# Rows 0-49 and 64-113 of TensorE's array for successive instances in turn, and the shift rows sent from ScalarE's queue

**Trace summary.** The page is one execution under the profiler, slowest core; times in us unless marked ns, Lnnn a source line. Parts: engine busy times, 40 slices in busy tenths (PEclk is TensorE's granted clock), DMA queues, the critical chain, the costliest instruction groups (busy, mean ns, idle before and its releaser), DMA issues.

```text
span 941.5 us, 25099 instructions
## 1 busy us (share of the span) xinstructions
PE 854.9 (91%) x7652; PEld 506.5 (54%) x7652; DVE 721.6 (77%) x1865; ACT 633.5 (67%) x1384; POOL 263.9 (28%) x412
## 2 busy tenths in 40 slices
PE   3687599999999999999999999999999997878995
PEld 2343255555555556555556555555555553534885
DVE  7684688878888878888887878787978785753666
ACT  2167277777778777777777777777777765647652
POOL 5102423232324232323233333323222122100233
PEclk9999799999999999999999999999999999989999
DMA  5423543534253433434343342534344223220011
GB/s 151 89 36 110 110 76 74 81 69 83 53 90 62 86 66 78 75 68 83 69 73 79 68 85 51 92 58 77 63 83 73 53 53 68 51 36 3 12 39 40
DMA packets 56533, 65.17 MB, mean 69 GB/s; under 512 B 5723, under 2 KB 50396, under 8 KB 51868
## 3 DMA queue, kind: packets, MB, share of 16 engines
q1 hardware_dynamic: 56482, 64.52, 36.2%
HBM read 42.69 MB, written 20.97 MB: 68 GB/s over the span
## 4 chain that ended last, share of the span: by engine, by line
PE 67%; DMA 14%; DVE 6%; issue 6%; ACT 3%; POOL 2%; DVEq 1%; SPq 1%; POOLq 0%; ACTq 0%
PE e_ps L729 18%; PE o_ps L747 18%; PE s_ps L719 15%; DMA qs<-shiftrow 10%; PE miscX L645 3%; PE miscY L670 3%; DMA ks<-part_scratch 3%; PE miscX L710 2%; DVE rowmax L1060 2%; PE miscY L657 2%; PE miscY L676 2%; PE miscX L701 1%; ACT probs L846 1%; DMA part_scratch<-parts 1%; PE o_ps L803 1%
## 5 line engine op out<-in xcount | busy, mean ns | idle before, releaser
L1060 DVE TENSOR_REDUCE rowmax<-s_ps 128x2 f32<-128x512 f32 x768 | 515.0, 685 | 155.9 <-PE s_ps L719 149.9
L846 ACT ACTIVATE probs<-e_ps 128x512 f32<-128x512 f32 x768 | 445.2, 597 | 193.6 <-PE e_ps L729 188.5
L719 PE MATMUL s_ps<-ks,qs 126*128 126x256 bf16 x1536 | 301.2, 278 | 31.8 <-DMA ks<-part_scratch 23.8
L729 PE MATMUL e_ps<-qs,ks 128*128 128x256 bf16 x1536 | 298.6, 276 | 15.2 <-DMA qs<-shiftrow 10.6
L747 PE MATMUL o_ps<-probs,vext 128*32 128x256 f32 x3072 | 246.1, 392 | 0.1
L729 PEld LDWEIGHTS e_ps<-qs,ks 128*128 128x128 bf16 x1536 | 118.4, 98 | 156.6 <-ACT probs L846 83.3
L719 PEld LDWEIGHTS s_ps<-ks,qs 126*128 126x128 bf16 x1536 | 148.7, 99 | 65.3 <-DVE rowmax L1060 20.8
L747 PEld LDWEIGHTS o_ps<-probs,vext 128*32 128x32 f32 x3072 | 60.6, 108 | 82.1 <-issue 77.1
L355 POOL TENSOR_TENSOR rest<-qk,parts 128x512 f32<-128x512 f32 x46 | 54.0, 1175 | 135.7 <-ACT parts L879 135.7
L363 POOL TENSOR_TENSOR parts<-rest,parts 128x512 bf16<-128x512 f32 x46 | 53.3, 1159 | 3.7
L531 POOL TENSOR_SCALAR var_epsa<-mva 128x2 f32<-128x2 f32 x16 | 3.5, 220 | 152.2 <-DVE mva L1111 152.2
(11 more groups left out here) (127 smaller groups left out, 860.3 us busy)
## 6 DMA issues: line engine op xcount, KB each, us to landing
part_scratch<-parts SPq DMA_DIRECT2D x48, 384.0 KB, 2.6
qs<-part_scratch SPq DMA_DIRECT2D x48, 192.0 KB
ks<-part_scratch SPq DMA_DIRECT2D x48, 192.0 KB
qs<-part_scratch SPq DMA_DIRECT2D x48, 128.0 KB
ks<-part_scratch SPq DMA_DIRECT2D x48, 128.0 KB
qs<-part_scratch SPq DMA_DIRECT2D x48, 64.0 KB
ks<-part_scratch SPq DMA_DIRECT2D x48, 64.0 KB
out<-result SPq DMA_DIRECT2D x16, 128.0 KB, 1.8
```

The source lines that it names most:

```text
L719: last = pe.matmul(s_ps[h % 2][:, q * T:(q + 1) * T], qs[r][0:SHIFT, h, q * 128:(q + 1) * 128], ks[r][0:SHIFT, h, :], start=True, stop=True)
L729: last = pe.matmul(e_ps[h % 2][:, q * T:(q + 1) * T], ks[r][:, h, q * 128:(q + 1) * 128], qs[r][:, h, :], start=True, stop=True)
L846: act.activation(probs[:, h, :], e_ps[h % 2][:, :], ACT.Exp).then_inc(e_done, 1)
L1060: dve.tensor_reduce(rowmax[:, h // HALF, :, h % HALF:h % HALF + 1], s_ps[h % 2][:, :].rearrange("p (q n) -> p q n", q=QT), AX_X, ALU.max). ...
```

**Starting point.**

- time, median of 3 (lowest to highest): 947.49 us (943.04 to 948.96)
- the profiled execution's own time: 943.48 us
- its span in the profile: 941.5 us
- mean granted TensorE clock: 0.986
- PE busy: 854.9 us (91%)
- DVE busy: 721.6 us (77%)
- ACT busy: 633.5 us (67%)
- POOL busy: 263.9 us (28%)
- share of the chain that ended last: PE, DMA, DVE: 67%, 14%, 6%

**Task.**

```python
# outer attention, 16 instances
energy = einsum('bqhd,bkhd->bhqk', q, k)
attn = softmax(energy / sqrt(D), axis=-1)
out = einsum('bhqk,bkhd->bqhd', attn, v)
x = x + layernorm(out)
# inner layer: m = 2 attentions, 32 instances
scores = einsum('mbhtk,mbhsk->mbhts', q, kk) / sqrt(KD)
ctx = einsum('mbhts,mbhsk->mbthk', softmax(scores, axis=-1), v)
x = x + einsum('btd,bm->btd', mha_out, mha_probs)
...
h = gelu(einsum('btd,bkdf->bktf', n2, fw1[topk_i]))
```

**Patch.** The stack of 48 rows stands on partitions 0-47 or 64-111, alternately from one instance to the next, with its two shift rows right behind it (48-49 or 112-113). The two products contract over 48 and 50 rows in place of 126 and 128, and their matmuls are issued in turn (one of each, twice). The loop's body holds two steps, since the half depends on the step's parity. The zeroing of `qs` and `ks` goes; rows of ones are sent to both halves. The transfer of the shift rows is issued by ScalarE, one head after it copied them; the stacking transfers wait for the instance six before, not three. The lists of work of the other slots get `send_shift` in the same way as the one shown.

```diff
 VW, VSTEP, ODD = 32, 36, 16
 HEAD_ORDER = [half + 2 * g + odd for half in (0, HALF) for odd in range(2) for g in range(4)]
-SHIFT = 126
+STACK = 48
+HALF_ROWS = 64
 
 RUNS = ((0, 1), (1, 2), (3, 3))
 
 KINDS = ("A", "B0", "B1")
 TAIL_STEP = 13
 LOOP_STEPS = (1, 11)
+UNROLL = 2
 
 
 INSTANCES = [("A", 0), ("A", 1), ("A", 2)]
...
+class LoopStep:
+
+
+    def __init__(self, k, odd):
+        self.k, self.odd = k, odd
+
+    def __add__(self, n):
+        return self.k + n
+
+    def __rmul__(self, n):
+        return n * self.k
+
+
 def known(k):
     return isinstance(k, int)
 
...
+def row_base(kind, k, off):
+
+    if known(k):
+        return HALF_ROWS * (PLACE[(kind, k + off)] % 2)
+    return HALF_ROWS * ((3 * (k.odd + off) + {"A": -4, "B0": 3, "B1": 4}[kind]) % 2)
 
 
 def turn3(kind, k, off):
...
     for k in range(LOOP_STEPS[0]):
         step(k)
-    with eng.Fori(*LOOP_STEPS) as k:
-        step(k)
+    first, end = LOOP_STEPS
+    with eng.Fori(0, (end - first) // UNROLL) as g:
+        for n in range(UNROLL):
+            step(LoopStep(UNROLL * g + (first + n), (first + n) % 2))
     for k in range(LOOP_STEPS[1], TAIL_STEP):
         step(k)
 
...
             def ones_rows(i):
 
-                sp.dma_start(ks[i][SHIFT:SHIFT + 2, :, :], onerow[:, :].rearrange("p (h n) -> p h n", h=H)).then_inc(ones_in, 16)
-
-            def shift_rows(k, kind, off, half):
-
-                i = place(kind, k, off)
-                wait(sp, shift_out, 2 * i + half + 1)
-                sp.dma_start(qs[ring3(kind, k, off)][SHIFT:SHIFT + 2, half * HALF:(half + 1) * HALF, :],
-                             shiftrow[:, half, :]).then_inc(shift_in[half], 16)
+                for base in (0, HALF_ROWS):
+                    sp.dma_start(ks[i][base + STACK:base + STACK + 2, :, :],
+                                 onerow[:, :].rearrange("p (h n) -> p h n", h=H)).then_inc(ones_in, 16)
 
             def store_parts(k, kind, off):
                 i, r = place(kind, k, off), ring3(kind, k, off)
...
                 i, r = place(kind, k, off), ring3(kind, k, off)
                 wait(sp, parts_out[r], 16 * (turn3(kind, k, off) + 1))
                 alone(sp, passed["sp"])
-                wait(sp, e_ready, 16 * (i - 2))
+                wait(sp, e_ready, 16 * (i - 5))
+                base = row_base(kind, k, off)
                 for c, n in RUNS:
                     for dst, first in ((qs, 0), (ks, 6 - n)):
-                        sp.dma_start(dst[r][KD * c:KD * (c + n), :, :],
+                        sp.dma_start(dst[r][base + KD * c:base + KD * (c + n), :, :],
                                      scratch[r, first:first + n].rearrange("c d h n -> (c d) h n")).then_inc(stacked[r], 16)
 
...
+                bring = NEXT.get(slot[0])
+                if bring and real(k, bring[1]):
+                    store_parts(k, *bring)
+                    stack_heads(k, *bring)
 
...
             for b in range(2):
                 store_parts(0, "A", b)
-                sp.wait_ge(zeroed, 2 * b + 2)
                 stack_heads(0, "A", b)
             sp.wait_ge(onerow_set, 1)
-            sp.wait_ge(zeroed, 6)
             for i in range(3):
                 ones_rows(i)
-            shift_rows(0, "A", 0, 0)
             store_parts(0, "A", 2)
-            shift_rows(0, "A", 0, 1)
             stack_heads(0, "A", 2)
-            shift_rows(0, "A", 1, 0)
-            shift_rows(0, "A", 1, 1)
-            shift_rows(0, "A", 2, 0)
-            shift_rows(0, "A", 2, 1)
...
-            def scores(k, kind, off, h):
-                i, r = place(kind, k, off), ring3(kind, k, off)
-                if h == 0:
-                    pe.wait_ge(stacked[r], 96 * (turn3(kind, k, off) + 1))
-                wait(pe, s_max, 16 * i + h - 1)
-                for q in range(QT):
-                    last = pe.matmul(s_ps[h % 2][:, q * T:(q + 1) * T], qs[r][0:SHIFT, h, q * 128:(q + 1) * 128],
-                                     ks[r][0:SHIFT, h, :], start=True, stop=True)
-                last.then_inc(s_ready, 1)
-
-            def shifted_scores(k, kind, off, h):
-                i, r = place(kind, k, off), ring3(kind, k, off)
-                if h % HALF == 0:
-                    pe.wait_ge(shift_in[h // HALF], 16 * (i + 1))
-                wait(pe, e_done, 16 * i + h - 1)
-                for q in range(QT):
-                    last = pe.matmul(e_ps[h % 2][:, q * T:(q + 1) * T], ks[r][:, h, q * 128:(q + 1) * 128],
-                                     qs[r][:, h, :], start=True, stop=True)
-                last.then_inc(e_ready, 1)
+            def scores(k, kind, off, h, q):
+                i, r, base = place(kind, k, off), ring3(kind, k, off), row_base(kind, k, off)
+                if q == 0:
+                    if h == 0:
+                        pe.wait_ge(stacked[r], 96 * (turn3(kind, k, off) + 1))
+                    wait(pe, s_max, 16 * i + h - 1)
+                last = pe.matmul(s_ps[h % 2][:, q * T:(q + 1) * T], qs[r][base:base + STACK, h, q * 128:(q + 1) * 128],
+                                 ks[r][base:base + STACK, h, :], start=True, stop=True)
+                if q == QT - 1:
+                    last.then_inc(s_ready, 1)
+
+            def shifted_scores(k, kind, off, h, q):
+                i, r, base = place(kind, k, off), ring3(kind, k, off), row_base(kind, k, off)
+                if q == 0:
+                    if h % HALF == 0:
+                        pe.wait_ge(shift_in[h // HALF], 16 * (i + 1))
+                    wait(pe, e_done, 16 * i + h - 1)
+                last = pe.matmul(e_ps[h % 2][:, q * T:(q + 1) * T], ks[r][base:base + STACK + 2, h, q * 128:(q + 1) * 128],
+                                 qs[r][base:base + STACK + 2, h, :], start=True, stop=True)
+                if q == QT - 1:
+                    last.then_inc(e_ready, 1)
 
             def probs_v(k, kind, off, quad, q):
 
...
             def run_slot(k, name, attend, maxima, last):
                 for h in heads_of(attend, maxima, last):
-                    if attend and real(k, attend[1]):
-                        shifted_scores(k, *attend, h)
-                    if maxima and real(k, maxima[1]):
-                        scores(k, *maxima, h)
+                    for q in range(QT):
+                        if attend and real(k, attend[1]):
+                            shifted_scores(k, *attend, h, q)
+                        if maxima and real(k, maxima[1]):
+                            scores(k, *maxima, h, q)
...
+            def send_shift(k, kind, off, half):
+                i = place(kind, k, off)
+                top = row_base(kind, k, off) + STACK
+                act.wait_ge(shift_out, 2 * i + half + 1)
+                act.dma_start(qs[ring3(kind, k, off)][top:top + 2, half * HALF:(half + 1) * HALF, :],
+                              shiftrow[:, half, :]).then_inc(shift_in[half], 16)
+
...
-                "B0": [(2, save_shift, "B0", 0, 1), (5, save_heads, "A", 2, 1), (10, save_v, "A", 3),
-                       (11, save_shift, "B1", 0, 0), (11, save_heads, "B0", 0, 0), (12, route_exp, 1)],
-                "B1": [(2, save_shift, "B1", 0, 1), (2, save_heads, "B0", 0, 1), (5, save_qk, "B1", 1, 0),
+                "B0": [(2, save_shift, "B0", 0, 1), (3, send_shift, "B0", 0, 1), (5, save_heads, "A", 2, 1), (10, save_v, "A", 3),
+                       (11, save_shift, "B1", 0, 0), (12, send_shift, "B1", 0, 0), (11, save_heads, "B0", 0, 0), (12, route_exp, 1)],
...
-            def clear(stack):
-                dve.memset(stack[:, :, :].bitcast(U32), 0).then_inc(zeroed, 1)
-
             for b in range(3):
-                if b == 0:
-                    clear(qs[b])
-                norm_x(0, b, 0)
-                norm_x(0, b, 1)
-                if b > 0:
-                    clear(qs[b])
-                norm_x(0, b, 2)
+                for part in range(3):
+                    norm_x(0, b, part)
                 if b == 1:
                     for n in range(3):
                         split_parts(0, "A", 0, n)
-                clear(ks[b])
```

More of the change, by code:

```diff
@@ L272, in sandwich_kernel @@
         passed = {e: sem(f"passed_{e}") for e in ("dve", "pool", "sp")}
-        zeroed = sem("zeroed")
         ones_in = sem("ones_in")
@@ L416, in run_slot @@
             def run_slot(k, slot):
-                name, attend, maxima, _last = slot
-                bring = NEXT.get(name)
-                if attend and real(k, attend[1]):
-                    shift_rows(k, *attend, 1)
-                if name in ("A", "B1"):
-                    if maxima and real(k, maxima[1]):
[L423 to L438, removed]
+                bring = NEXT.get(slot[0])
+                if bring and real(k, bring[1]):
+                    store_parts(k, *bring)
+                    stack_heads(k, *bring)
             NEXT = {"B0": ("B0", 1), "B1": ("B1", 1), "A": ("A", 4), "first B0": ("B0", 1), "first B1": ("B1", 1),
@@ L467, in _ @@
```

(43 more changed lines are left out.)

**Estimate beforehand.** TensorE was taken to bound the kernel where the change acts, with VectorE the next limit. 947 us less 66 and 4 (a few us for the dropped zeroing) gave 877 us, between 835 and 925.

**Outcome.** The edit cost 7.1% of the run time.

The changed kernel takes 1,014.78 us (median of 4, 1,007.41 to 1,020.34) against 947.38 us: 1.0715 times the time before, 95% interval 1.0637 to 1.0792. It is slower by 67 us.

A forecast was written before the change was run, and what follows sets the result against it.

The forecast's parts named there:

- TensorE bounds the kernel: Where the change acts, TensorE is busy for 236.09 of 240 us in the steady stretch, VectorE 199.15, ScalarE 182.78.
- the halves overlap, 0.22 us a head: A head's two score products run side by side on opposite row halves; full overlap over 736 heads gives 162 us.
- VectorE becomes the limit at about 91% busy: VectorE as next limit allows 9% off the roughly 780 us of paired work, near 68 us.
- Changes of the array's division give back 80 us: Whole-array jobs between heads cause some 550 more changes of division at an estimated 0.15 us, 80 us back.
- count as even: Shift rows from ScalarE's queue: shorter TensorE waits (12.9 and 8.3 us) against up to 60 us of ScalarE issues.
- the halves don't overlap: Strongest slower case: nothing saved, new division changes paid, 947 and 80, about 1,025 us; slower by over 1% 0.08.

**Why the prediction was wrong.**

The prediction was 877 us, 70 us faster; measured was 1,015 us, 67 us slower. The two products did run side by side. The gain was outweighed by two costs that the sum put at nothing. The first is the loop: it had to become two steps long, and at each of its four jumps back all engines now stop together, for up to 8.3 us, with a slower TensorE clock behind it. That alone, put into the kernel before, makes 983 us of 944 (ratio 1.041), and taking the loop out of the changed kernel brings 1,015 down to 972 us (1.0304): 4 of the 7 per cent.

The second is the transfer of the shift rows. TensorE now waits for it, its clock falls to the lower level (0.50, 1.2 GHz) behind the waits, and it returns late because the products use few rows of the array. Without the loop, leaving out these transfers takes the kernel from 972 to 901 us: 72 us, of which the kernel before also paid some, with its shorter waits. With both left out the changed kernel takes 901 us, 114 us less than with them and 44 us less than the kernel before: they are what made it slower. Point by point:

- **TensorE bounds the kernel, and the halves overlap, 0.22 us a head: right.** At the upper clock the two products start 0.01 us apart, and from the first to the last start of a head's four matmuls it is 0.12 us in place of 0.34.
- **VectorE becomes the limit at about 91% busy, near 68 us to gain (the sum took 66): near in the steady stretch, not over the whole.** With the loop written out and the shift transfers left out, VectorE was 89% busy in the steady stretch and the rate 8% up, but the kernel took 900.6 us, 44 us less than before. VectorE was a limit beside others: it still waited 68.7 us in 600 for TensorE. The figure is without the transfers, so it is a bound and not a version.
- **Changes of the array's division give back 80 us: right in kind, the size too high.** A column-tiled group on its own takes 0.77 us from score product to score product before and after, so the 0.41 us that a weight load waits behind it is no such price. But an fp32 transpose or projection over the whole array between two score products takes 0.24 to 0.29 us longer than before, and 0.10 to 0.23 us longer where it shares the gap with a column-tiled group. It does so with every instance on one half as well, and with each half filled up to 64 rows, but not with all products on one array of 128 rows. Over the 186 gaps of 160 to 400 us that is 18 us, near 60 us over 780 us, an estimate. (With every instance on one half, 40 us at full clock ran 9.0 matmul records per us against 9.3 before, which would be less, some 25 us; it is a short sample.)
- **A term was missing: the loop.** The diff shows the body doubled, and the sum had no price for it; it cost 39 to 42 us. The queues that load instructions moved 72 and 67 packets, before 28 and 23; with the doubled loop alone 71 and 68. So a body of one step was not loaded anew at each round and one of two steps is. Written out, the kernel moved 60 and 46 and had no such stop, so neither loading nor jumping costs that much alone: a jump to a body that has to be loaded again does. The Trainium skill, Runtime: NRT & Kernel Launch, Instruction fetch mechanics, says that a taken jump whose target is not in the engine's small instruction window forces a fetch before execution goes on; the packets and the stops at the jumps agree.
- **The shift rows "count as even": wrong.** ScalarE's queue as such was a gain: with it, on one array of 128 rows and in the same long loop, the kernel took 977.7 us against 983.1 without, and the two sums of waits for the shift rows fell from 17.0 and 12.8 to 4.3 and 5.2 us. But with the halves at work the slots around the transfer got shorter and the transfer hardly did: in the chain that ended last (160 to 760 us) it takes 4.0 to 6.3 us, before 4.4 to 6.1. For instance, TensorE was ready for the rows 4.7 us after their issue before (issued at 395.0, ready at 399.7 us) and 2.5 us after it now (458.9 and 461.5). TensorE's longest wait for it rose from 1.4 to 4.4 us, and the two sums of waits, from 12.9 and 8.3 to 26.9 and 24.7 us. That ScalarE issues the transfer up to 1.7 us after its copy is not the reason: before the waits of 2 us and more it was issued within 0.05 us. Without loop and transfers 900.6 us, with the transfers 972.4: 72 us.
- **The clock was taken as given: wrong, and it makes small stops dear.** At a mean clock of 0.876 over 1,018.6 us, TensorE stood at the lower level for about 253 us (twice 0.124 of the span), before for about 26. In slices that lie mostly at it TensorE got through 63 to 68 matmul records in 10 us, at the upper level some 100. The longest such stretch, 61 us from about 76 us on, lies in the first slots. Contraction over 48 and 50 rows in place of 126 and 128 is the reason that it returns late: with all instances on rows 0-49 the kernel took 1,275 to 1,453 us, the clock at 0.50 for 440 us in a row under a TensorE that was busy for 431.73 of them; filled up to 128 rows with zeros, it took 978 us at a clock of 0.963. In the changed kernel itself, zeros up to 64 rows in each half took 1,015 down to 995 us and the clock from 0.876 to 0.911.

The strongest way to the slower side was named as "the halves don't overlap". They did. The kernel got slower by what the overlap needed (a parity, hence a longer loop), by a transfer that the shorter slots no longer hid, and by what it took away (the zero rows).

Not tried: how the 72 us divide between the waits themselves and the slower clock behind them; what the same transfers cost the kernel before; and the written-out kernel with padded halves. The low clock in the first slots, where some have one product on one half, fits the same reading (from 80 to 140 us it is 0.52 in the changed kernel, 0.73 with each half filled up to 64 rows, 0.89 before), but was not isolated.

**What to carry to other kernels.**

Before a change that shortens the steady work, list what it needs elsewhere: a loop body that doubles can be a cost of its own. It shows in waits with no releaser on all engines at once, with more packets on the instruction queues; the packets alone say little, as the written-out kernel has them too, without the stops. Rows of zeros in a contraction are not free weight to be shed where TensorE's clock matters: after halving the rows, look at the granted clock before looking at the busy share, and fill each half up; here that gave 20 us back. And transfers that were just hidden behind a slot come out when the slot gets shorter, so they have to be moved earlier first; no run here tried that.

**What the runs showed of the hardware.**

- The granted clock depends on the rows of the array in use and not only on whether TensorE has work: busy for 431.73 of 440 us with products over 48 and 50 rows, all on one half, it stayed at 0.50 (about 100 matmul records in 20 us), and with rows of zeros up to 128 it was at 1.00 in the steady stretches of the same order of work. With both halves at work at once, 98 rows, and no stops it was at 1.00 from 160 to 600 us.
- A pair of products on the two halves of the rows (48 and 50 rows, 256 columns, bf16) starts 0.01 us apart, and pairs follow each other after 0.12 us at the upper clock; at the lower clock after 0.19 us.
- A projection over the whole array (fp32, 128 columns, four matmuls) between two score products took 0.55 us from product to product where these used 126 and 128 rows, and 0.84 us where they used one half or two, with 48 and 50 rows or with 62 and 64; a group on column tiles took 0.77 us in both.
- A loop body of two steps cost 39 to 42 us in five rounds, some 10 us for each of the four jumps back with the slower clock behind them, where a body of one step had no stop in ten rounds.
- The clock that a trace names can be off: 1.00 in the first 280 us of the run with every instance on one half, with matmul starts 0.21 us apart as at 0.50.
